# Wide attention: a new split of the eight matmul banks, transposes three heads behind, and a new order of the projection pieces

## The chip, the cores and the metric

The kernel runs on one core of a Trainium2 chip. The metric is the device time of one execution in microseconds (us). The kernel uses the core's TensorE (PE, matmuls), VectorE (DVE), ScalarE (ACT) and GpSimd (POOL), and SyncE (SP) as a queue for DMAs. The engines run side by side, each strictly in the order of its own queue, and wait for each other by semaphores.

## The reference, cut to what matters

Sixteen sequences of 112 tokens with 256 features go through four layers. Each layer is an attention block followed by a feed-forward block; the keys and values come from a context of 375 rows per sequence. Layers 2 and 3 hold the attention that the change is about: 16 heads of 64 features, so that queries, keys and values are 1024 wide (called wide here). Layer 3 has biases, layer 2 has none:

```python
def _L3_xattn_ref(query, key, value, W_Query, ..., B_Output):    # H, D = 16, 64
    q = query @ W_Query + B_Query
    k = key @ W_Key + B_Key
    v = value @ W_Value + B_Value
    q, k, v = (t.reshape(B, L, H, D).transpose(0, 2, 1, 3) for t in (q, k, v))
    scores = jnp.einsum('bhqd,bhkd->bhqk', q, k) / D ** 0.5
    probs = jax.nn.softmax(scores, axis=-1)
    out = jnp.einsum('bhqk,bhkd->bqhd', probs, v).reshape(B, Lq, H * D)
    return out @ W_Output + B_Output
...
x = x + _L2_xattn_ref(_layernorm(x), ctx_1024, ctx_1024, L2_xattn_Wq, ...)
x = x + _L2_ffn_ref(_layernorm(x), ...)
x = x + _L3_xattn_ref(_layernorm(x), ctx_1024, ctx_1024, L3_xattn_W_Query, ...)
x = x + _L3_ffn_ref(_layernorm(x), ...)
```

Layers 0 and 1 and all feed-forward blocks are in the kernel too and are not touched.

## The kernel before, in words

`cross_attention` is called for layer 0 (narrow, heads of 16 features) and for layers 2 and 3 (wide). All of the change is behind the flag `wide`. A wide call takes the sixteen sequences one after another; one sequence is a batch here. Within a batch each engine runs a loop over 16 steps, one for each head h (`heads` of PE at L501, of ACT at L601, of POOL at L644, of DVE at L784).

What PE does in step h, in this order:

1. `scores(b, h)`: two matmuls (L440, L442) into bank `psS[h % 2]`. It waits until ACT's exponential has read that bank for head h-2, and for a first head of a pair also until the keys of the pair are there.
2. `turn` (L465): three transposes of the probabilities of an earlier head, here h-2 (`lag`), into bank `psT[h % 2]`. It waits until POOL has weighed that head (L641) and until ACT has copied the earlier contents of the bank out.
3. `pair_values` (L480), on every even step: twelve matmuls, the probabilities of heads h-4 and h-3 times the values, into a bank `psO`.
4. The pieces that `order` (L147) lists for this step. They are the projections of the next batch, cut up: `K0` to `K7` (keys, 6 matmuls each, L387), `V0` to `V5` (values, 6 each, L394), `Q0`, `Q1` (queries, 16 each, L379), `L0`, `L1` (transposes of the normalised tokens, L372); and `Y0`, `Y1`, the output projection of the batch before (L422, with bias also L425).

All pieces share two banks, the `ring` (banks 6 and 7), in turns: the function `slots` gives each piece the bank that the piece two places before it in the order had, and PE does not start a piece until that earlier one has been taken out of the bank (the first wait in `piece`, L362 on). Who takes a piece out: ACT takes L and V (L566, L580). A K piece is taken by both: ACT writes each of its two halves (L570, two instructions), and for each half DVE then computes the remainder that a rounded number leaves (L691, two instructions); only after the second of these does the piece count as taken. DVE takes Q (L712, with bias L707) and Y (L701).

What ACT does in step h: copy the transposed probabilities out (L595), then the exponential of head h (L607), which waits for DVE's maximum of that head, then its share of the step's pieces.

What DVE does in step h: the maximum of head h over its 375 scores (L749, `head_max`), then small work tied to fixed steps (statistics of the next batch's tokens, their normalisation, the copy of the outputs `divide`, the splits of the queries and, after the pieces of step 8, of the context of the batch after next), and its share of the pieces. The order is written out by hand; nothing is chosen at run time.

What POOL does in step h: the reciprocal of the row sums (L639) and the weighing of the 375 probabilities of each row (L641); once in a batch also the reciprocal root for the normalisation (L633).

SP loads the context of the batch after next once it has been split, and copies the split queries (L332).

Of the kernel before, what the change touches and what calls it, by code (L numbers as in the profile page):

```python
# [55 lines left out]
def before(b, h, d):  # L56

    return (b, h - d) if h >= d else (b + -1, h - d + H)
# [65 lines left out]
def cross_attention(nc, core, name, ctx_in, w, dh, mask=None):  # L124
# [19 lines left out]
    biased = "bk" in w  # L144
    wide = EC > 2
    if wide:
        order = {0: ["V0"], 1: ["K0"], 2: ["V1"], 3: ["K1"], 4: ["V2"], 5: ["K2", "Y0"], 6: ["L0", "L1"],  # L147
                 7: ["Y1"], 8: ["K3"], 9: ["K4", "K5"], 10: ["Q0"], 11: ["V3"], 12: ["Q1"],
                 13: ["K6", "K7"], 14: ["V4"], 15: ["V5"]}
    else:  # L150
        order = {0: ["K0"], 2: ["K1"], 5: ["O0"], 7: ["Y0", "L0", "L1"], 9: ["Q0"], 10: ["V0"],
                 12: ["V1"], 14: ["V2"]}
# [1 line left out]
                    "V0", "V1", "V2", "V3", "V4", "V5"]  # L154
    every = [p for ps in order.values() for p in ps]
    first_pieces = [p for p in first_pieces if p in every]
    lag = 2 if wide else 1
    NB = 4 if wide else 2
    per_batch = {"L": 2, "Q": NQ, "K": EC, "V": NV, "O": 0 if wide else NOT, "Y": NY}

# [1 line left out]
    with ctx:  # L162
# [70 lines left out]
        made = {c: core.counter(f"made_{c}") for c in "LQKVOY"}  # L233
        taken = {c: core.counter(f"taken_{c}") for c in "LQKVOY"}
        nweights = 4 + (4 if biased else 0) + (4 if mask else 0)
        psS, psT, psO, ring = core.bank[0:2], core.bank[2:4], core.bank[4:6], core.bank[6:8]

        def count(piece, b):

# [3 lines left out]
        def pieces_at(h, b_first, b_last):  # L243

            for p in order.get(h, []):
                if p[0] in "OY":
                    if not b_first:
                        yield p, -1
                elif not b_last:
                    yield p, 1  # L250

        def slots(b_first):

            last_two = first_pieces[-2:] if b_first else every[-2:]
            before_ = [(last_two[0], 0), (last_two[1], 0)]
            out, n = {}, 0
            for h in range(H):
                for p, d in pieces_at(h, b_first, False):
                    out[p] = (n % 2, before_[n % 2])
                    before_[n % 2] = (p, d)  # L260
                    n += 1
            assert n % 2 == 0
            return out

        def first_slots():
            out, before_ = {}, [None, None]
            for n, p in enumerate(first_pieces):
                out[p] = (n % 2, before_[n % 2])
                before_[n % 2] = (p, 0)
            assert len(first_pieces) % 2 == 0  # L270
            return out

        def last_slots():
# [22 lines left out]
        with nc.Block() as block:  # L296
# [64 lines left out]
            def _(pe):  # L361
# [95 lines left out]
                def turn(b, h):  # L457

                    if wide:
                        pe.wait_ge(weighed.sem, weighed.at(H * b.n + h + 1))  # L460
                        pe.wait_ge(probsT_ready.sem, probsT_ready.at(H * b.n + h - 1))
                    else:
                        pe.wait_ge(exped.sem, exped.at(H * b.n + h + 1))
                    for j in range(J):
                        ins = pe.transpose(psT[h % 2][0:SJ, j * T:(j + 1) * T],  # L465
                                           probs[h % NB][:, j * SJ:(j + 1) * SJ], core.ident[0:T, 0:T])
                    ins.then_inc(turned.sem, 1)

                def pair_values(b, h):

                    pe.wait_ge(probsT_ready.sem, probsT_ready.at(H * b.n + h + 2))
                    if h == 0:
                        pe.wait_ge(taken["V"].sem, taken["V"].at(NV * b.n + NV))
                    if h % G == 0:

                        pe.wait_ge(o_ready.sem, o_ready.at(NG * b.n + h // G - 1))
                    bank, at = psO[(b.par * NG + h // G) % 2], h % G // 2 * T
                    for j in range(J):
# [20 lines left out]
                def heads(b, b_first, b_last, split_next=True):  # L499
                    where = slots(b_first)  # L500
                    for h in range(H):  # L501
                        scores(b, h)
                        if not (b_first and h < lag):
                            turn(*before(b, h, lag))
                        if wide and h % 2 == 0 and not (b_first and h < 4):
                            pair_values(*before(b, h, 4))
                        if not wide and not (b_first and h < 2):
                            values(*before(b, h, 2))
                        for p, d in pieces_at(h, b_first, b_last):
                            at, (prior, pd) = where[p] if not b_last else last_where[p]  # L510
                            piece(p, b + d, (at, (prior, b + pd)))
# [9 lines left out]

                def tail(b):
                    if wide:
                        turn(b, H - 2)
                        pair_values(b, H - 4)
                        turn(b, H - 1)
                        pair_values(b, H - 2)
                    else:
                        turn(b, H - 1)
                        values(b, H - 2)  # L530
                        values(b, H - 1)
                    where = last_slots()
                    for p in [p for p in every if p[0] in "OY"]:
                        at, (prior, d) = where[p]
                        piece(p, b, (at, (prior, b + d)))


                last_where, prior_ = {}, [(every[-2], 0), (every[-1], 0)]
# [15 lines left out]
            def _(act):  # L554
# [37 lines left out]
                def take_probsT(b, h):  # L592

                    act.wait_ge(turned.sem, turned.at(H * b.n + h + 1))
                    act.activation(probsT[h % NB][:, :, :],  # L595
                                   psT[h % 2][0:SJ, 0:J * T].rearrange("p (j t) -> p j t", t=T), ACT.Copy)\
# [20 lines left out]

                def tail(b):
                    if wide:
                        take_probsT(b, H - 2)  # L620
                        take_probsT(b, H - 1)
# [7 lines left out]
            def _(pool):  # L629
# [13 lines left out]

                def heads(b, b_first, b_last, split_next=True):  # L644
                    for h in range(H):
                        weigh(b, h)
                        if h == 2 and not b_last:
                            rstd(b + 1)

                if wide:  # L650
                    run(heads, rstd, None, lambda b: None, pool)
# [9 lines left out]
            def _(dve):  # L661
# [90 lines left out]
                def take_probsT(b, h):  # L752

                    dve.wait_ge(turned.sem, turned.at(H * b.n + h + 1))
                    dve.tensor_copy(probsT[h % 2][:, :, :],  # L755
                                    psT[h % 2][0:SJ, 0:J * T].rearrange("p (j t) -> p j t", t=T))\
                        .then_inc(probsT_ready.sem, 1)

                def take_o(b, g):

                    dve.wait_ge(pv_done.sem, pv_done.at(H // 2 * b.n + (g + 1) * G // 2))
                    src = psO[(b.par * NG + g) % 2][:, 0:G // 2 * T].rearrange("p (c t) -> p c t", t=T)
# [21 lines left out]
                def heads(b, b_first, b_last, split_next=True):  # L784
                    where = slots(b_first)
                    tails = [p for p in every if p[0] in "OY"]
                    for h in range(H):
                        head_max(b, h)
                        if not wide and not (b_first and h < 1):
                            take_probsT(*before(b, h, 1))  # L790
                        if h == 1 and not b_last:
                            normalise_start(b + 1)
                        if h == 3 and not b_first:
                            divide(b + -1, NG - 1)
                        if h == 4 and not b_last:
                            normalise_end(b + 1)
                        if h == 6 and mask and not b_last:
                            bar(b + 1)
                        if wide and not b_last and h in (12, 14):
                            low_queries(b + 1, (h - 12) // 2)  # L800
                            dve.drain()
                        if NG == 2 and h == 11:
                            divide(b, 0)
                        for p, d in pieces_at(h, b_first, b_last):
                            take(p, b + d, where[p][0] if not b_last else tails.index(p) % 2)
# [1651 lines left out]
```

## Time and profile before

| what | value |
|---|---|
| time, median of 3 runs | 4182.86 us (4180.19 to 4185.95) |
| time of the profiled execution | 4184.96 us |
| its span | 4182.0 us |
| PE matmuls busy | 3506.5 us, 84% of the span |
| DVE, ACT, POOL busy | 1750.9, 1662.0, 1172.1 us (42%, 40%, 28%) |
| mean granted clock of TensorE | 0.915 of 2.4 GHz |

The span is the time from the first to the last instruction in the trace; the execution's own time has 2.96 us more around it. The two wide attention stages lie at about 1888 to 2680 us (layer 2) and 2950 to 3785 us (layer 3). The busy shares are averages over the whole kernel; a stage has to be read by itself. An idle time in brackets at the end of a timeline line is that of the engine just before the instruction, with what ended it.

### The profile page before, as it was taken

How to read it: one execution, taken by the hardware profiler on the slowest of the kernel's cores; microseconds unless marked ns; L12 is line 12 of the kernel's file. 1: busy time of each engine (PE TensorE's matmuls, PEld its weight loads, DVE VectorE, ACT ScalarE, POOL GpSimd, SP SyncE). 2: the span in 40 equal slices, each digit the busy share in tenths (PEclk: the TensorE clock that was granted, in tenths of full speed). 3: DMA queues.
4: the chain of work that ended last, by engine and by line, in shares of the span. 5: the costliest groups of instructions: out<-in, count | busy, mean ns of one | idle time of the engine just before them, and what ended most of it. 6: DMA issues, size and time to landing. Idle time of an engine off the chain costs nothing. (4 is left out here: it accounts for less than half of the span.)

```text
span 4182.0 us, 67176 instructions
## 1 busy us (share of the span) xinstructions
PE 3506.5 (84%) x21502; PEld 2833.4 (68%) x21502; DVE 1750.9 (42%) x3720; ACT 1662.0 (40%) x4553; POOL 1172.1 (28%) x1296
## 2 busy tenths in 40 slices
PE   5999992995988864956999999669599999997999
PEld 4777772884655653645888888558488878875665
DVE  3555552001225640015555555400455555553444
ACT  2333331442225541214655665323355555551111
POOL 0000003002000002023666666410366565661000
PEclk9999995998998977988999999779799999997999
DMA  3000002895110004331111111077211111100001
GB/s 116 12 11 11 11 2 84 307 321 194 46 33 0 0 2 131 120 95 37 26 25 29 32 26 22 11 253 266 82 26 29 25 29 25 25 19 12 23 19 33
DMA packets 171607, 268.94 MB, mean 64 GB/s; under 512 B 94314, under 2 KB 143276, under 8 KB 153644
## 3 DMA queue, kind: packets, MB, share of 16 engines
q1 hardware_dynamic: 163820, 249.20, 19.3%
q0 software_dynamic: 7680, 18.36, 1.7%
q8 instruction: 61, 1.00, 0.1%
q14 instruction: 46, 0.38, 0.0%
HBM read 208.78 MB, written 29.36 MB: 57 GB/s over the span
## 5 line engine op out<-in xcount | busy, mean ns | idle before, releaser
L641 POOL TENSOR_SCALAR L_probs<-L_probs,L_inverse 112x375 f32<-112x375 f32 x512 | 642.6, 1255 | 87.6 <-issue 87.6
L607 ACT ACTIVATE L_probs<-bank,L_negmax 112x375 f32<-112x375 f32 x768 | 439.4, 572 | 490.3 <-DVE L_negmax L749 489.8
L749 DVE TENSOR_REDUCE L_negmax<-bank 112x1 f32<-112x375 f32 x768 | 419.6, 547 | 496.5 <-PE bank L442 271.2
L465 PEld LDWEIGHTS bank<-ident,L_probs 112*125 112x125 f32 x2304 | 359.2, 191 | 178.6 <-issue 54.9
L639 POOL TENSOR_TENSOR L_inverse<-L_sums,neg_one 112x1 f32<-112x1 f32 x512 | 313.9, 613 | 520.1 <-ACT L_probs L607 517.3
L465 PE MATMUL bank<-ident,L_probs 112*125 112x112 f32 x2304 | 384.9, 276 | 68.1 <-POOL L_probs L641 63.5
L595 ACT ACTIVATE L_probsT<-bank 125x336 f32<-125x336 f32 x512 | 231.4, 452 | 290.0 <-PE bank L465 279.9
L691 DVE SCALAR_TENSOR_TENSOR L_keys_hl<-bank,L_bk,L_keys_hl 64x376 fp32r<-64x376 f32 x256 | 155.7, 608 | 124.3 <-ACT L_keys_hl L570 121.3
L480 PE MATMUL bank<-L_probsT,v 125*64 125x112 f32 x3072 | 205.6, 269 | 1.1 <-ACT L_probsT L595 1.1
L454 PE MATMUL bank<-L_kT,L_q 128*112 128x375 f32 x512 | 203.5, 478 | 0.0
L379 PE MATMUL bank<-L_hT,wq 128*128 128x112 f32 x1024 | 156.3, 316 | 51.3 <-DVE L_keys_hl L691 50.3
L440 PE MATMUL bank<-L_keys_hl,L_q_hh 128*112 128x376 f32 x512 | 189.3, 370 | 0.8 <-ACT L_probs L607 0.8
L691 DVE SCALAR_TENSOR_TENSOR L_keys_hl<-bank,L_keys_hl 64x376 fp32r<-64x376 f32 x256 | 140.1, 547 | 113.6 <-ACT L_keys_hl L570 110.7
L379 PEld LDWEIGHTS bank<-L_hT,wq 128*128 128x128 f32 x1024 | 144.0, 225 | 62.7 <-DVE L_keys_hl L691 56.8
L442 PE MATMUL bank<-L_keys_hl,L_q_ll 128*112 128x376 f32 x512 | 174.5, 341 | 0.0
L495 PE MATMUL bank<-L_v,L_probsT 125*112 125x16 f32 x1536 | 172.4, 238 | 0.1
L495 PEld LDWEIGHTS bank<-L_v,L_probsT 125*112 125x112 f32 x1536 | 171.4, 178 | 0.2 <-DVE L_probsT L755 0.2
L480 PEld LDWEIGHTS bank<-L_probsT,v 125*64 125x64 f32 x3072 | 150.2, 137 | 28.9 <-ACT L_probsT L595 1.5
L1394 ACT ACTIVATE L0t_hidden<-bank,L0t_b 128x128 f32<-128x128 f32 x280 | 103.0, 368 | 167.2 <-PE bank L1354 148.5
L387 PE MATMUL bank<-L_ctx_hi,L_wk_hi 128*128 128x376 f32 x512 | 153.3, 381 | 11.2 <-DVE L_keys_hl L691 9.7
L570 ACT ACTIVATE L_keys_hl<-bank,L_bk 64x376 fp32r<-64x376 f32 x256 | 145.7, 569 | 35.5 <-PE bank L387 29.8
L1569 ACT ACTIVATE L3d_silu<-bank 128x448 f32<-128x448 f32 x72 | 39.2, 544 | 301.5 <-PE bank L1533 301.5
(268 smaller groups left out, 7060.7 us busy)
## 6 DMA issues: line engine op xcount, KB each, us to landing
L0t_w<-in_F_w SPq DMA_DIRECT2D x70, 1024.0 KB, 5.2
L2t_w<-in_F_w SPq DMA_DIRECT2D x42, 1024.0 KB, 5.2
L_ctxT<-in_ctxT SPq DMA_DIRECT2D x48, 375.0 KB, 3.4
L1t_w<-in_F_w SPq DMA_DIRECT2D x16, 1024.0 KB, 6.3
L_q_hh<-L_q_hh SPq DMA_DIRECT2D x128, 112.0 KB, 2.4
L_q_ll<-L_q_ll SPq DMA_DIRECT2D x128, 112.0 KB, 2.4
slots_in<-zeros SPq DMA_DIRECT2D x4, 1792.0 KB, 16.5
L1x_ctxT<-in_ctxT SPq DMA_DIRECT2D x16, 375.0 KB, 3.0
```

Of the source, the lines that this page charges most:

```text
L379: ins = pe.matmul(bank[:, (c - 4 * m) * T:(c - 4 * m + 1) * T], wq[:, k, c * P:(c + 1) * P], hT[:, k, :], start=(k == 0), stop=(k == DC - 1))
L440: pe.matmul(psS[h % 2][0:T, 0:SP], q_hh[b.par][:, h, :], keys_hl[b.par][:, h, :], start=True, stop=False)
L454: pe.matmul(psS[h % 2][0:T, 0:S], q[b.par][:, h, :], kT[b.par][:, h * dh // P, :], start=False, stop=True).then_inc(scored.sem, 1)
L465: ins = pe.transpose(psT[h % 2][0:SJ, j * T:(j + 1) * T], probs[h % NB][:, j * SJ:(j + 1) * SJ], core.ident[0:T, 0:T])
L480: ins = pe.matmul(bank[i * dh:(i + 1) * dh, at:at + T], v[b.par][0:SJ, j, (h + i) * dh:(h + i + 1) * dh], probsT[(h + i) % NB][:, j, :], s ...
L495: ins = pe.matmul(bank[0:T, h % G * dh:(h % G + 1) * dh], probsT[h % 2][:, j, :], v[b.par][0:SJ, j, h * dh:(h + 1) * dh], start=(j == 0), ...
L595: act.activation(probsT[h % NB][:, :, :], psT[h % 2][0:SJ, 0:J * T].rearrange("p (j t) -> p j t", t=T), ACT.Copy)\
L607: act.activation(probs[h % NB][:, :], psS[h % 2][0:T, 0:S], ACT.Exp, bias=negmax[b.par][:, h:h + 1], accum_out=sums[b.par][:, h:h + 1]).th ...
L639: pool.tensor_tensor(inverse[b.par][:, h:h + 1], sums[b.par][:, h:h + 1], core.neg_one[0:T, :], ALU.pow)
L641: pool.tensor_scalar(probs[h % NB][:, :], probs[h % NB][:, :], inverse[b.par][:, h:h + 1], None, ALU.mult)\
L691: ins = dve.scalar_tensor_tensor(out=keys_hl[b.par][other, 2 * m + i, :], in0=bank[rows, 0:SP], scalar=bk[rows, m:m + 1] if biased else 0. ...
L749: dve.tensor_reduce(negmax[b.par][:, h:h + 1], psS[h % 2][0:T, 0:S], AX, ALU.max, negate=True).then_inc(maxed.sem, 1)
```

## The change

The eight banks are dealt out anew in the wide case: two for scores as before, one for the transposed probabilities (was two), one for the outputs (was two), and four in the ring. Two of the four, places 2 and 3, hold K pieces alone, in turns by the piece's number; places 0 and 1 are shared by all the other pieces, in turns in the order list. `lag` goes from 2 to 3, so `turn` works on head h-3, and the pair of values is done on odd steps, for heads h-5 and h-4. Because the two banks became one, `turn` now waits until the transposes of the head just before have been copied out, and the first values of an output group wait until the group just before has been copied out. The order list is new. Some of DVE's and POOL's small tasks move: the statistics of the next batch from step 1 to 0, the second `divide` of the last batch from 3 to 4, the normalisation from 4 to 2, the first `divide` from 11 to 12, and POOL's reciprocal root from after head 2 to before head 0. The number of instructions of every kind stays the same.

```diff
     if wide:
-        order = {0: ["V0"], 1: ["K0"], 2: ["V1"], 3: ["K1"], 4: ["V2"], 5: ["K2", "Y0"], 6: ["L0", "L1"],
-                 7: ["Y1"], 8: ["K3"], 9: ["K4", "K5"], 10: ["Q0"], 11: ["V3"], 12: ["Q1"],
-                 13: ["K6", "K7"], 14: ["V4"], 15: ["V5"]}
+        order = {0: ["K0", "K1"], 1: ["K2"], 2: ["K3"], 3: ["L0", "L1", "V0"], 4: ["V1"], 5: ["K4"], 6: ["Y0"],
+                 7: ["V2"], 8: ["Y1"], 9: ["K5"], 10: ["Q0"], 11: ["V3"], 12: ["Q1"], 13: ["V4"],
+                 14: ["K6"], 15: ["V5", "K7"]}
...
-    lag = 2 if wide else 1
+    lag = 3 if wide else 1
...
+        if wide:
+            psS, psT, psO, ring = core.bank[0:2], core.bank[2:3], core.bank[3:4], core.bank[4:8]
+        else:
+            psS, psT, psO, ring = core.bank[0:2], core.bank[2:4], core.bank[4:6], core.bank[6:8]
+
+        def own_bank(p):
+            return wide and p[0] == "K"
...
                 for p, d in pieces_at(h, b_first, False):
+                    m = int(p[1])
+                    if own_bank(p):
+                        out[p] = (2 + m % 2, ("K%d" % ((m - 2) % EC), d if m >= 2 else d - 1))
+                        continue
                     out[p] = (n % 2, before_[n % 2])
...
                     if wide:
                         pe.wait_ge(weighed.sem, weighed.at(H * b.n + h + 1))
-                        pe.wait_ge(probsT_ready.sem, probsT_ready.at(H * b.n + h - 1))
+                        pe.wait_ge(probsT_ready.sem, probsT_ready.at(H * b.n + h))
...
-                        pe.wait_ge(o_ready.sem, o_ready.at(NG * b.n + h // G - 1))
-                    bank, at = psO[(b.par * NG + h // G) % 2], h % G // 2 * T
+                        pe.wait_ge(o_ready.sem, o_ready.at(NG * b.n + h // G))
+                    bank, at = psO[0], h % G // 2 * T
...
-                        if wide and h % 2 == 0 and not (b_first and h < 4):
-                            pair_values(*before(b, h, 4))
+                        if wide and h % 2 == 1 and not (b_first and h < 5):
+                            pair_values(*before(b, h, 5))
...
                     for h in range(H):
+                        if h == 0 and not b_last:
+                            rstd(b + 1)
                         weigh(b, h)
-                        if h == 2 and not b_last:
-                            rstd(b + 1)
...
-                        if h == 1 and not b_last:
+                        if h == (0 if wide else 1) and not b_last:
                             normalise_start(b + 1)
-                        if h == 3 and not b_first:
+                        if h == (4 if wide else 3) and not b_first:
                             divide(b + -1, NG - 1)
-                        if h == 4 and not b_last:
+                        if h == (2 if wide else 4) and not b_last:
                             normalise_end(b + 1)
...
-                        if NG == 2 and h == 11:
+                        if NG == 2 and h == 12:
                             divide(b, 0)
```

The first batch's pieces, made ahead of the loop, follow the same rule of places; the work left after the last head is extended by one head.

## Rows read from the trace of the kernel before

**Rows 1.** Stretch, length, busy PE, PEld, DVE, ACT, POOL (instructions), granted clock, DMA share, GB/s.

```profile
...
1979.00:2590.00 611.00, 572.57 (x4240) 508.24 (x4238) 354.04 (x678) 364.61 (x937) 394.63 (x430) 0.97 0.12 27
2026.07:2072.14 46.07, 42.97 (x328) 37.86 (x326) 27.44 (x53) 28.11 (x72) 30.43 (x34) 1.00 0.13 29
2072.14:2119.40 47.26, 44.34 (x328) 39.52 (x327) 27.06 (x53) 27.98 (x72) 30.24 (x34) 0.96 0.12 28
2103.00:2106.40 3.40, 3.40 (x18) 3.39 (x17) 1.51 (x4) 1.12 (x3) 1.29 (x3) 0.50 0.01 3
2589.40:2633.60 44.20, 42.93 (x328) 37.79 (x327) 26.02 (x51) 28.11 (x72) 30.38 (x33) 1.00 0.10 22
3045.00:3694.00 649.00, 597.22 (x4291) 523.78 (x4290) 368.86 (x678) 383.25 (x936) 393.74 (x430) 0.96 0.12 26
3194.80:3243.20 48.40, 44.27 (x332) 38.63 (x331) 28.60 (x52) 29.60 (x73) 30.48 (x34) 1.00 0.12 27
3693.60:3740.00 46.40, 44.10 (x331) 38.44 (x330) 27.02 (x51) 29.41 (x72) 30.29 (x34) 1.00 0.10 21
...
```

**Rows 2.** Waits, 13 batches of layer 2 (total us, times, longest).

```profile
...
PE bank L379 <- DVE L_keys_hl L691: 22.1, 13, 1.7
PE bank L465 <- POOL L_probs L641: 15.0, 16, 1.1
...
```

**Rows 3.** The same view, 13 batches of layer 3.

```profile
...
PE bank L379 <- DVE L_keys_hl L691: 24.8, 13, 1.9
PE bank L465 <- POOL L_probs L641: 24.0, 31, 1.5
...
```

**Rows 4.** Timeline of PE, third batch of layer 2 (start, duration, instruction).

```profile
...
2030.39 0.33 PE L440 MATMUL bank<-L_keys_hl,L_q_hh 128*112 128x376 f32 x1
...
2030.98 0.59 PE L387 MATMUL bank<-L_ctx_hi,L_wk_hi 128*128 128x376 f32 x2
...
2032.10 0.34 PE L440 MATMUL bank<-L_keys_hl,L_q_hh 128*112 128x376 f32 x1
...
2033.57 0.73 PE L394 MATMUL bank<-L_wv_hi,L_ctx_hi 128*125 128x512 f32 x2
...
2035.07 0.34 PE L440 MATMUL bank<-L_keys_hl,L_q_hh 128*112 128x376 f32 x1
...
2054.09 0.80 PE L480 MATMUL bank<-L_probsT,v 125*64 125x112 f32 x12
2056.58 2.04 PE L379 MATMUL bank<-L_hT,wq 128*128 128x112 f32 x16 [1.69 <-DVE L_keys_hl L691]
...
```

**Rows 5.** Timeline of ACT in the same batch.

```profile
...
2031.60 0.57 ACT L607 ACTIVATE L_probs<-bank,L_negmax 112x375 f32<-112x375 f32 x1
...
2032.30 0.98 ACT L570 ACTIVATE L_keys_hl<-bank 64x376 fp32r<-64x376 f32 x2
...
2034.53 0.58 ACT L607 ACTIVATE L_probs<-bank,L_negmax 112x375 f32<-112x375 f32 x1 [0.77 <-DVE L_negmax L749]
...
2044.76 0.57 ACT L607 ACTIVATE L_probs<-bank,L_negmax 112x375 f32<-112x375 f32 x1
...
2045.39 0.42 ACT L566 ACTIVATE L_hT<-bank 128x112 f32<-128x112 f32 x2
...
2054.35 0.57 ACT L607 ACTIVATE L_probs<-bank,L_negmax 112x375 f32<-112x375 f32 x1 [2.37 <-DVE L_negmax L749]
...
2058.28 0.57 ACT L607 ACTIVATE L_probs<-bank,L_negmax 112x375 f32<-112x375 f32 x1 [0.91 <-DVE L_negmax L749]
...
```

**Rows 6.** Timeline of ACT, third batch of layer 3.

```profile
...
3101.04 1.16 ACT L570 ACTIVATE L_keys_hl<-bank,L_bk 64x376 fp32r<-64x376 f32 x2
...
3103.49 0.57 ACT L607 ACTIVATE L_probs<-bank,L_negmax 112x375 f32<-112x375 f32 x1 [0.81 <-DVE L_negmax L749]
...
3124.69 0.57 ACT L607 ACTIVATE L_probs<-bank,L_negmax 112x375 f32<-112x375 f32 x1 [2.40 <-DVE L_negmax L749]
...
3128.96 0.57 ACT L607 ACTIVATE L_probs<-bank,L_negmax 112x375 f32<-112x375 f32 x1 [0.88 <-DVE L_negmax L749]
...
```

More of the change, by code:

```diff
@@ L235, in cross_attention @@
         nweights = 4 + (4 if biased else 0) + (4 if mask else 0)
-        psS, psT, psO, ring = core.bank[0:2], core.bank[2:4], core.bank[4:6], core.bank[6:8]
+        if wide:
[4 more added lines that the diff above has]
+            return wide and p[0] == "K"
         def count(piece, b):
@@ L252, in slots @@
         def slots(b_first):
-            last_two = first_pieces[-2:] if b_first else every[-2:]
+            last_two = [p for p in (first_pieces if b_first else every) if not own_bank(p)][-2:]
             before_ = [(last_two[0], 0), (last_two[1], 0)]
@@ L265, in first_slots @@
         def first_slots():
-            out, before_ = {}, [None, None]
-            for n, p in enumerate(first_pieces):
+            out, before_, n = {}, [None, None], 0
+            for p in first_pieces:
+                m = int(p[1])
+                if own_bank(p):
+                    out[p] = (2 + m % 2, ("K%d" % (m - 2), 0) if m >= 2 else None)
+                    continue
                 out[p] = (n % 2, before_[n % 2])
                 before_[n % 2] = (p, 0)
-            assert len(first_pieces) % 2 == 0
+                n += 1
+            assert n % 2 == 0
             return out
@@ L464, in turn @@
                     for j in range(J):
-                        ins = pe.transpose(psT[h % 2][0:SJ, j * T:(j + 1) * T],
+                        ins = pe.transpose(psT[h % len(psT)][0:SJ, j * T:(j + 1) * T],
                                            probs[h % NB][:, j * SJ:(j + 1) * SJ], core.ident[0:T, 0:T])
@@ L523, in tail @@
                     if wide:
+                        turn(b, H - 3)
                         turn(b, H - 2)
@@ L535, in tail @@
                         piece(p, b, (at, (prior, b + d)))
-                last_where, prior_ = {}, [(every[-2], 0), (every[-1], 0)]
+                closing = [p for p in every if not own_bank(p)][-2:]
+                last_where, prior_ = {}, [(closing[0], 0), (closing[1], 0)]
                 for n, p in enumerate([p for p in every if p[0] in "OY"]):
@@ L595, in take_probsT @@
                     act.activation(probsT[h % NB][:, :, :],
-                                   psT[h % 2][0:SJ, 0:J * T].rearrange("p (j t) -> p j t", t=T), ACT.Copy)\
+                                   psT[h % len(psT)][0:SJ, 0:J * T].rearrange("p (j t) -> p j t", t=T), ACT.Copy)\
                         .then_inc(probsT_ready.sem, 1)
@@ L619, in tail @@
                     if wide:
-                        take_probsT(b, H - 2)
-                        take_probsT(b, H - 1)
+                        for h in range(H - lag, H):
+                            take_probsT(b, h)
                     where = last_slots()
@@ L755, in take_probsT @@
                     dve.tensor_copy(probsT[h % 2][:, :, :],
-                                    psT[h % 2][0:SJ, 0:J * T].rearrange("p (j t) -> p j t", t=T))\
+                                    psT[h % len(psT)][0:SJ, 0:J * T].rearrange("p (j t) -> p j t", t=T))\
                         .then_inc(probsT_ready.sem, 1)
@@ L761, in take_o @@
                     dve.wait_ge(pv_done.sem, pv_done.at(H // 2 * b.n + (g + 1) * G // 2))
-                    src = psO[(b.par * NG + g) % 2][:, 0:G // 2 * T].rearrange("p (c t) -> p c t", t=T)
+                    src = psO[0][:, 0:G // 2 * T].rearrange("p (c t) -> p c t", t=T)
                     cs = slice(g * G // 2, (g + 1) * G // 2)
```

## The prediction

> **What bounds the kernel now.** I began with the busy shares of the page. TensorE leads with 84%, but that is an average over stages, so I went to the two wide attention stages alone. The busy times by stretch show 13 steady batches of layer 2 in 611.0 us, 47.0 each, with PE busy in 572.57, and 13 of layer 3 in 649.0, 49.9 each [rows 1]. POOL, the next busiest, has 30.4 us of work in a batch of 46 to 47. So no other engine sets the pace by its amount of work; PE does, less what it waits. The waits view names PE's two large waits: Q0 on a DVE key subtraction, once a batch, 1.7 us in layer 2 and 1.9 in layer 3, and the transposes on POOL, up to 1.1 and 1.5 us [rows 2, 3]. PE's timeline shows the first: the values end, and Q0 starts 1.69 us later, when K4 has left its ring bank [rows 4].
>
> Some waits cost twice. The batch from 2026.07 took 46.07 us at full clock. The next took 47.26, and just behind its Q0 wait lies a stretch of 3.4 us with a granted clock of 0.50, that is 1.2 GHz instead of 2.4. So one fall costs about 1.2 us; with PE fully fed it can cost no more than half the stretch, 1.7 [rows 1]. Layer 3 has batches of 48.4 without a fall against 49.9 in the mean.
>
> PE's own work in a batch ("the floor") is the busy 42.97 of an undisturbed batch less about 0.2 for each of its four waits, since a matmul before a wait is counted to its full end where a fed one is overlapped: 42.2 us. Layer 3: 44.27 less five times 0.2, 43.3 [rows 1].
>
> **The change part by part.** No instruction is added or removed, so the floor stays.
>
> *K pieces get two banks of their own.* Q0 and Q1 no longer stand behind K4 and K5, so the 1.7 and 1.9 us waits [rows 2, 3] go. DVE's backlog after the context split remains, but the exponential of head 9 that it delays is needed by PE only at scores(11), and I find it there in time.
>
> *Lag 3.* A weighed head is used one step later, at least 1.7 us more; the waits on POOL were 1.1 and 1.5 at most [rows 2, 3], so they go: 15.0/13 = 1.2 and 24.0/13 = 1.8 us a batch.
>
> *One transposes bank.* turn(h-3) waits for ACT's copy of head h-4, which ACT does before exponential h-1. Normally this is long done. It is late only where ACT stands behind a chain of key pieces (below).
>
> *One output bank.* Values of the second group (step 13) wait for DVE's divide in step 12, behind a maximum and the low query split. By my count it ends just as PE gets there. Bounds 0 to 0.3 us a batch, taken 0: PE has about 2.5 us of other work in between.
>
> *Small tasks of DVE and POOL.* The statistics and the normalisation fit beside ACT's exponential and key copies, where they already lay at steps 1 and 4; the durations of the chain below were read with statistics in them. The queries' splits and SP's copies stay at steps 12 and 14. All counted at nothing; what covers the reciprocal root moved before head 0 is the third step of lag, a step being at least 0.59 + 1.12 = 1.7 us long [rows 4]. Without this cover turn(0) would wait as long as that one small instruction takes.
>
> *The new order.* Here is what is late next. K7 closes step 15, K0 and K1 fill step 0, K2 and K3 follow in steps 1 and 2, and step 3 has L0, L1, V0. The shared places 0 and 1 now go round without K pieces: L0 takes 0, L1 takes 1, V0 takes 0 again. So V0 waits until ACT has copied L0 out. ACT does that in its step 3, behind the exponential of head 3, which needs DVE's maximum of head 3, which stands in DVE's queue behind K3's two subtractions, and these behind ACT's copies of K3, behind exponential 2, and so on back to K7. It is one chain through ACT and DVE, and each link can be read. In layer 2, K piece copied to next exponential: 2032.30 to 2034.53, 2.23 us. Exponential to exponential with one K piece: 2031.60 to 2034.53, 2.93. With two: 2054.35 to 2058.28, 3.93. Exponential to L copy: 2044.76 to 2045.39, 0.63, and L0's part of the 0.42 for both, 0.3 [rows 5]. So from K7 ready to V0 allowed: 2.23 + 3.93 (K0, K1) + 2.93 (K2) + 2.93 (K3) + 0.93 + 0.05 = 13.0. In layer 3 with its biases the links are 2.45 and 4.27 [rows 6], and one K piece takes 2.45 + 0.70 (2031.60 to 2032.30 [rows 5]) = 3.15: 2.45 + 4.27 + 2 x 3.15 + 0.93 + 0.05 = 14.0.
>
> PE's work between the end of K7 and V0, from starts to starts: scores and transposes 0.59, K 1.12, scores, transposes and values 1.47, V 1.50 [rows 4]. Step 0: 0.59 + 2.24; step 1: 1.47 + 1.12; step 2: 0.59 + 1.12; step 3 up to V0: 1.47 + about 0.2 for the Ls. Sum 8.8. PE is through with it 4.4 us (5.4 in layer 3) before V0 may start, counting 0.2 from K7's last matmul to its being ready. After V0 nothing else holds PE up, so the period is
>
> - layer 2: 42.2 - 8.8 + 0.2 + 13.0 = 46.6 us at full clock;
> - layer 3: 43.3 - 8.8 + 0.2 + 14.0 = 48.7 us.
>
> The idle time of about 4 us lies in a few parts: some 0.2 each at K1 and K2 (their bank), 0.7 (layer 3: 1.5) at turn(0), whose bank ACT frees late, and about 3 at V0. It is longer than every wait behind which the clock fell before, so I take one fall a batch. Between 1.2 and 1.7 I take 1.3 for layer 2 and 1.5 for layer 3, where turn(0)'s wait may bring a second fall in some batches. Below this is the case without falls, above it two falls (both rivals).
>
> Sum against the profiled execution, 4184.96 us with a span of 4182.0:
> - layer 2, 13 steady batches: (46.6 + 1.3 - 47.0) x 13 = +11.7
> - layer 3, 13 steady batches: (48.7 + 1.5 - 49.9) x 13 = +3.9
> - batch 14 of each, which has no context split and hence no Q0 wait before, at 44.2 and 46.4 [rows 1]: 47.9 - 44.2 = +3.7 and 50.2 - 46.4 = +3.8
> - first batch, last batch and the pieces ahead: V0 of the first pieces no longer waits for K6's bank, and POOL's backlog at the last batch is smaller; not more than 2 us a stage either way, as one or two waits of the size in [rows 2]; taken -2 each, -4.
>
> Total +19: 4204 in the profile's terms. The median shown is 2.1 below the profiled execution, so 4202 us.
>
> A rule bears on this. The trace has the same gap at Q0 in 13 batches of 13 [rows 2]. The Trainium skill (Perfetto Trace Analysis, Identifying Performance Opportunities) says that a gap repeating on the engine that ought to be saturated can mean that SBUF or PSUM does not suffice for the next tile. Going by it alone, more ring banks would close the gap; that is the third rival below. The row agrees that a bank is what Q0 waits for, but what frees it is a queue on DVE, and there the change adds no room.
>
> **The rivals.**
>
> *The clock holds.* The chain works as I say, but the shorter waits it is made of do not bring the clock down. Price: no 1.3 and 1.5. Layer 2: -0.4 x 13 + 2.4, layer 3: -1.2 x 13 + 2.3, ends -4: about -20, 4163 us, faster. It decides at a fall's cost of 0.6 us averaged over 28 batches, where the total is zero. For it: batches with waits of up to 1.69 ran at clock 1.00 [rows 1, 4]. Against it: V0's wait is nearly twice that.
>
> *Two falls a batch.* turn(0)'s wait brings one and V0's another, PE being slow for longer. Another 1.0 us in each of 28 batches: +28, 4230 us. For it: the two waits of layer 3 before gave two falls in most batches, as its mean of 49.9 against 48.4 suggests. Against it: a part of the second stretch lies in the idle time and costs nothing.
>
> *The banks suffice.* ACT reaches L0 in time and PE never waits: (47.0 - 42.2) x 13 + (49.9 - 43.3) x 13 + 2.0 + 3.1 = 153 us less, 4030. Nothing in the trace supports an ACT that overtakes its own queue; it needs that I misread V0's place.
>
> *The links shrink.* The chain is shorter than read, since ACT and DVE overlap more when both are behind. At 1 us a batch shorter: -28, 4174, no change or a little faster.
>
> **How the numbers follow.** This kernel's measurement can tell about 0.2%, 8.4 us, from no change. Forecast (one fall, +19, own range 4188 to 4218): 0.60. Two falls: 0.13, slower. Clock holds: 0.11, faster. Links shrink, half of it no change and half faster: 0.10. Banks suffice: 0.06, faster. Of the forecast's 0.60 about 0.08 lies within 0.2%. Slower: 0.52 + 0.13 = 0.65. No change: 0.08 + 0.05, and 0.03 from the edge of the first rival: 0.16. Faster: 0.19. The range reaches down to the first rival and up to the second, 4162 to 4230.
>
> **What would show it.** Right: in the waits, L379 behind L691 and L465 behind POOL are gone, and PE L394 waits about 3 us once a batch for ACT L566, 28 times and in both first batches; L465 waits for ACT L595; the steady batch is 47.9 and 50.2 us with a 3.4 us stretch at 0.50 behind V0's wait; batch 14 is no longer shorter than the others. Wrong: no wait at L394, or one below 1 us; steady batches below 46 us; PE waits at L480 for divide, or at L440 for an exponential.

## The result, and the profile after

Measured: 4218.3 us (4215.06 to 4223.59, 4 runs) against 4184.35 of before, a ratio of 1.0084 with a 95% interval of 1.0066 to 1.0101. The change makes the kernel slower by 34 us in these runs. Run again beside the kernel before (`c_after`, 5 runs, 4215.32 us against 4189.61) the ratio is 1.0059 (1.0045 to 1.0073), about 25 us. The forecast was 4202 us, +19, and slower with a chance of 0.65.

These are the busy times of the changed kernel, to be set beside [rows 1], with the same columns: 13 batches of layer 2, one batch of it, a stretch within that batch, 13 batches of layer 3, and a stretch within the second of those:

```profile
...
1992.40:2614.90 622.50, 577.57 (x4240) 512.14 (x4239) 353.70 (x676) 364.44 (x937) 395.41 (x429) 0.96 0.12 27
2137.00:2184.70 47.70, 44.29 (x328) 39.32 (x327) 27.28 (x53) 28.00 (x73) 30.09 (x34) 0.96 0.12 27
2149.60:2153.00 3.40, 3.40 (x12) 2.87 (x11) 1.08 (x2) 1.60 (x4) 0.91 (x2) 0.50 0.00 0
3078.20:3732.60 654.40, 599.62 (x4292) 525.76 (x4291) 366.33 (x677) 383.49 (x937) 394.39 (x429) 0.94 0.12 26
3139.50:3146.30 6.80, 5.47 (x15) 4.55 (x16) 1.59 (x3) 2.57 (x8) 2.19 (x4) 0.50 0.00 0
...
```

A steady batch takes 622.5/13 = 47.9 us in layer 2 (47.0 before) and 654.4/13 = 50.3 in layer 3 (49.9). PE does not have more work than before; what is busy beyond [rows 1] is the same work at half the clock. Each batch of layer 2 now has a stretch like the one at 2149.6. In layer 3 each batch has one unbroken stretch too, which lasts 6.8 us, like the one at 3139.5, in ten batches and 3.4 us in three.

What PE waits for in those batches (total us, times, longest), layer 2 and then layer 3:

```profile
...
PE bank L409 <- ACT L_hT L583: 35.1, 13, 2.7
...
PE bank L480 <- ACT L_probsT L612: 5.4, 13, 0.5
...
PE bank L495 <- DVE L_oT L785: 3.1, 13, 0.4
...
```

```profile
...
PE bank L409 <- ACT L_hT L583: 37.9, 13, 2.9
...
PE bank L480 <- ACT L_probsT L612: 9.4, 13, 0.8
PE bank L402 <- DVE L_keys_hl L708: 6.9, 26, 0.3
...
```

Both waits of [rows 2, 3] are gone. In their place stands one at L409, a V piece, on ACT L583, the copy of L: once a batch, 2.7 us and 2.9 us. PE's timeline shows the place, transposes of head 0, values, L, and then V0:

```profile
...
2143.37 0.33 PE L457 MATMUL bank<-L_keys_hl,L_q_ll 128*112 128x376 f32 x1
2144.11 0.58 PE L480 MATMUL bank<-ident,L_probs 112*125 112x112 f32 x3 [0.41 <-ACT L_probsT L612]
2144.61 0.80 PE L495 MATMUL bank<-L_probsT,v 125*64 125x112 f32 x12
2145.34 0.43 PE L387 MATMUL bank<-ident,L_normed 112*128 112x112 f32 x2
2148.48 0.73 PE L409 MATMUL bank<-L_wv_hi,L_ctx_hi 128*125 128x512 f32 x2 [2.71 <-ACT L_hT L583]
...
```

The stretch at half the clock begins 1.1 us after this V0 has started. In layer 3 it begins earlier, while PE still waits for V0:

```profile
...
3140.82 1.21 PE L409 MATMUL bank<-L_wv_hi,L_ctx_hi 128*125 128x512 f32 x2 [2.92 <-ACT L_hT L583]
...
```

And this is ACT before that V0 of layer 2: K7's copy, four exponentials, L's copy. The starts are what is to be read:

```profile
...
2135.89 0.98 ACT L587 ACTIVATE L_keys_hl<-bank 64x376 fp32r<-64x376 f32 x2 [0.43 <-PE bank L402]
...
2138.12 0.57 ACT L624 ACTIVATE L_probs<-bank,L_negmax 112x375 f32<-112x375 f32 x1 [0.77 <-DVE L_negmax L766]
...
2142.05 0.57 ACT L624 ACTIVATE L_probs<-bank,L_negmax 112x375 f32<-112x375 f32 x1 [0.91 <-DVE L_negmax L766]
...
2144.83 0.57 ACT L624 ACTIVATE L_probs<-bank,L_negmax 112x375 f32<-112x375 f32 x1 [0.78 <-DVE L_negmax L766]
...
2147.61 0.57 ACT L624 ACTIVATE L_probs<-bank,L_negmax 112x375 f32<-112x375 f32 x1 [0.78 <-DVE L_negmax L766]
...
2148.17 0.41 ACT L583 ACTIVATE L_hT<-bank 128x112 f32<-128x112 f32 x2
...
```

The links, from one start to the next, are 2.23, 3.93, 2.78 and 2.78 us, where [rows 5] gave 2.23, 3.93 and 2.93. From the end of ACT's copy of the last K piece to the next exponential, ACT only copies one set of transposes and waits for DVE's maximum, four times over; nothing on PE is in this path. V0 may start at 2148.48.

### The profile page after: what moved, and what is told of

The parts are those of the page before. It is cut to its first block and busy times, and to the rows that moved or that the text cites. A ratio compares the mean times of both kernels' runs of the same rounds, so it can differ in the third digit from the quotient of the medians.

```text
span 4221.8 us, 67006 instructions
## 1 busy us (share of the span) xinstructions
PE 3521.3 (83%) x21502; PEld 2850.0 (68%) x21502; DVE 1747.5 (41%) x3720; ACT 1662.1 (39%) x4553; POOL 1172.7 (28%) x1296
## 5 line engine op out<-in xcount | busy, mean ns | idle before, releaser
L409 PE MATMUL bank<-L_wv_hi,L_ctx_hi 128*125 128x512 f32 x384 | 158.0, 497 | 83.8 <-ACT L_hT L583 83.8
L495 PE MATMUL bank<-L_probsT,v 125*64 125x112 f32 x3072 | 205.9, 269 | 4.9 <-DVE L_oT L785 3.1
L597 ACT ACTIVATE v<-bank 125x512 f32<-125x512 f32 x192 | 114.5, 596 | 204.8 <-PE bank L409 204.8
L495 PEld LDWEIGHTS bank<-L_probsT,v 125*64 125x64 f32 x3072 | 150.6, 137 | 34.8 <-DVE L_oT L785 4.9
L1371 PE MATMUL bank<-L0t_xT,L0t_w 128*128 128x128 f32 x1120 | 140.2, 286 | 30.8 <-DMA L0t_b<-in_F_b 30.7
L1371 PEld LDWEIGHTS bank<-L0t_xT,L0t_w 128*128 128x128 f32 x1120 | 136.6, 201 | 39.0 <-issue 38.2
```

The source lines that it names most:

```text
L495: ins = pe.matmul(bank[i * dh:(i + 1) * dh, at:at + T], v[b.par][0:SJ, j, (h + i) * dh:(h + i + 1) * dh], probsT[(h + i) % NB][:, j, :], s ...
L1371: ins = pe.matmul(psH[f % 4][:, 0:tile], w1[t.par][:, k, f * P:(f + 1) * P], xT[:, k, :], start=(k == 0), stop=(k == DC - 1))
```

## The experiments

Each profile can be cut into stages at ACT's table loads. Times in us; the steady batch is the mean of batches 1 to 13 (the first is 0), from one head's maximum to the same head's in the next batch. A stretch of 6.8 us at 1.2 GHz counts as two of 3.4. The ratios given with the experiments are to the kernel before run beside each of them, whose median was 4187.5 to 4191.1 us and not the 4184 of the first line; small differences are better read from the stages:

| kernel | median | layer 2: stage, batch | layer 3: stage, batch | feed-forward of layer 0 | 3.4 us stretches at 1.2 GHz in the 26 batches |
|---|---|---|---|---|---|
| before | 4184 | 790.4, 46.96 | 840.0, 49.91 | 333.9 | 26 |
| after | 4218 | 805.0, 47.89 | 847.2, 50.34 | 345.5 | 37 |
| c_before | 4184 | 790.5, 46.96 | 840.6, 49.90 | 336.0 | 26 |
| c_after | 4215 | 805.2, 47.90 | 845.9, 50.40 | 343.7 | 37 |
| e1_l_later | 4065 | 736.4, 43.27 | 768.2, 45.19 | 342.7 | 0 |
| e7_v0_first | 4144 | 776.4, 45.89 | 810.9, 47.73 | 345.0 | 9 |
| e2_k3_later | 4154 | 776.8, 45.73 | 816.6, 48.52 | 340.7 | 16 |
| e8_fill | 4162 | 780.5, 46.26 | 815.2, 48.20 | 343.9 | 0 |
| e3_old_order | 4071 | 736.5, 43.35 | 768.8, 45.27 | 341.7 | 0 |
| e5_lag_only | 4111 | 753.1, 44.40 | 801.1, 47.48 | 342.1 | 12 |
| e4_spread | 4074 | 735.8, 43.28 | 772.8, 45.68 | 339.8 | 4 |
| e6_k5_later | 4091 | 746.4, 44.22 | 779.5, 45.86 | 337.5 | 1 |
| p1_pad | 4183 | 790.8, 46.95 | 837.0, 49.90 | 339.7 | 26 |

**Controls: `c_before`, `c_after`, `p1_pad`.** The first two are the kernels unchanged. The third is the kernel before with

```diff
+            pool.memset(core.neg_one[:, :], -1.0)
+            pool.drain()
             pool.memset(core.neg_one[:, :], -1.0)
```

> The kernel before, unchanged, as a control. In the two profiles so far only about 22 us of the change's 34 lie in the two wide attention stages (805.1 against 790.4 us, and 847.2 against 840.0); 18 us of the profiled executions lie in the feed-forward stages of layers 0 and 2, which the change doesn't touch (345.5 against 333.9, and 277.0 against 271.1). Theory 'chance': these stages vary by about 10 us from one execution to another, so this one may have anything from 330 to 346 in the first. Theory 'the new program makes them slower': this one again has 334 and 271, within 2 us.

> The changed kernel, unchanged, beside the control. Ratio to before 1.008. Theory 'chance': its feed-forward stages come out somewhere else than 345.5 and 277.0, and the ratio goes by the attention stages alone, about 1.005 to 1.006. Theory 'the new program makes them slower': 345 and 277 again, ratio 1.008. In both, the attention stages repeat within 1 us: 805 and 847.

> The kernel before with one drain and one more tiny memset of GpSimd at the very start, which changes nothing that the stages do, but every other instruction's place in the program. In the profiles so far layer 0's feed-forward stage takes 333.9 and 336.0 us in the kernel before, 339.8 to 345.5 in the seven profiles of the changed programs, all with the same work there. Theory 'any other program does it': 340 or more here too, the kernel some 8 us slower than before. Rival 'chance': anything, 334 included; rival 'it belongs to the change': 334 to 336.

Ratios to before: 0.9989 (0.9976 to 1.0003), 1.0059 (1.0045 to 1.0073), 0.9986 (0.9973 to 0.9999). The attention stages of the two kernels repeat within 1.3 us, with the padding within 4. The untouched feed-forward stage does not: 333.9 and 336.0 in the kernel before, 343.7 and 345.5 in the changed one, but 339.7 with the padding, which as a whole is not slower, and 337.5 to 345.0 in the others. So 20 to 22 us of the change's loss are its own (805.2 - 790.5 + 845.9 - 840.6 = 20.0 in the controls); the rest of each pair's difference lies in stages that do the same work. What makes them differ is not shown. Against a cost of the change itself stands the padded kernel before, at 339.7; against chance alone stands that the kernel before, unpadded, had the two lowest values of all in its two profiles. One padding was tried, so a part that goes with the program's layout stays open.

**`e1_l_later`: V0 no longer behind the Ls.**

```diff
-        3: ["L0", "L1", "V0"], ... 6: ["Y0"], 7: ["V2"], 8: ["Y1"],
+        3: ["V0"],             ... 6: ["Y0", "L0"], 7: ["L1", "V2"], 8: ["Y1"],
```

> The changed kernel with L0 moved from step 3 to step 6 and L1 to step 7, so that V0 in step 3 has V4 before it in its bank, taken long ago. Nothing else. Theory 'V0 waits for L0 at the end of ACT's chain': PE's 2.7 to 2.9 us wait at V0 goes and with it the fall of the clock; what remains is some 0.2 each at K1 and K2 and 0.7 (1.5 in layer 3) at the transposes: steady batches of 43.6 us in layer 2 (47.8 now) and 45.7 in layer 3 (50.4), about 4095 us in all. Rival 'the single banks for transposes and outputs and the third step of lag cost it': the wait moves elsewhere, to scores or transposes, batches within 1 us of 47.8 and 50.4, about 4205 us or more. Rival 'the clock falls anyway': batches near 45 and 47, 4130 us.

Measured 4065.05 us, a ratio of 0.9698 (0.9683 to 0.9713): 150 us less than the changed kernel, by two pieces of 0.2 us moved. Busy times and PE's waits in layer 2:

```profile
...
1984.10:2546.60 562.50, 552.90 (x4240) 493.32 (x4239) 353.32 (x678) 359.81 (x937) 394.18 (x430) 1.00 0.13 30
2995.70:3583.10 587.40, 570.65 (x4292) 500.18 (x4291) 365.14 (x676) 379.53 (x937) 393.56 (x429) 1.00 0.13 28
...
```

```profile
...
PE bank L480 <- ACT L_probsT L612: 5.4, 13, 0.5
...
PE bank L495 <- DVE L_oT L785: 3.0, 13, 0.4
...
```

The clock is at 1.00 in both stretches, the wait at L409 is gone, and nothing took its place: 0.4 us a batch at the transposes. The chain through ACT and DVE is still there (its work is the same), but PE no longer meets its end. The batches came out within 0.6 us of the expectation; both rivals fall. In both stages this kernel is within 1 us of `e3_old_order` below, which has the order of before: the whole loss by the new order is these two pieces, and the rest of it, taken together, neither gains nor costs.

**`e7_v0_first`: another piece before the same end.**

```diff
-        3: ["L0", "L1", "V0"],
+        3: ["V0", "L0", "L1"],
```

> The changed kernel with V0 ahead of L0 and L1 in step 3, nothing else. By the places, V0 now follows V4 and starts at once, but L1 follows V0 and waits until ACT has copied V0 out, at the end of the same chain as L0 was, 0.3 us later. Theory 'the end of ACT's chain is what counts, whichever piece stands before it': the wait moves from L409 to L1's transposes (L372's place), at 1.7 us in place of 2.8, since V0's 1.5 us now lie ahead of it; batches of 45.5 (layer 2) at full clock, 46.5 with a fall, and 47.8 to 49 in layer 3; about 4180 us. Rival 'the Ls are the trouble because they wait for the normalisation': V0 gone ahead leaves no wait over 0.5, 43.5 and 45.5, 4070 us.

Measured 4143.96, ratio 0.9890 (0.9874 to 0.9907). PE's waits in layer 2:

```profile
...
PE bank L387 <- ACT v L597: 22.3, 13, 1.7
...
PE bank L480 <- ACT L_probsT L612: 5.4, 13, 0.5
...
```

As expected the wait moved to L1 (L387), on ACT's copy of V0, at 22.3/13 = 1.7 us. The batch of 45.89 lies inside 45.5 to 46.5, that of layer 3, 47.73, just below its 47.8. The clock fell in only 9 of 26 batches. In all it was 36 us faster than the 4180 expected, but most of that is a slip in the expectation's total: its own batches, 13 of each layer, lie 18 to 46 us below those of before, which from 4189.61 gives 4144 to 4172. What counts is not L but how soon a shared place is asked for again while ACT is behind.

**`e2_k3_later`: a shorter chain.**

```diff
-        2: ["K3"], 3: ["L0", "L1", "V0"], 4: ["V1"],
+                   3: ["L0", "L1", "V0"], 4: ["V1", "K3"],
```

> The changed kernel with K3 moved from step 2 to step 4, behind V1. L0, L1, V0 stay in step 3. Theory 'the chain of key pieces through ACT and DVE is the length that counts': the chain to L0 loses one link of 2.93 (3.15) us but keeps a maximum and an exponential, the normalisation now standing in it, about 1.2; PE loses 1.12 of work ahead of V0. V0's wait falls from 2.9 to 1.5 us, batches at full clock of 46.0 in layer 2 and 47.9 in layer 3 (46.6 and 48.7 now), some of them without a fall of the clock; in all 4180 to 4205 us. Rival 'V0 waits for something else, L's transposes or normalisation': V0's wait stays at 2.7 or more and batches at 47.8 and 50.4, 4215 us.

Measured 4153.95, ratio 0.9915 (0.9895 to 0.9936), better than the 4180 expected at best. PE's waits in layer 2:

```profile
...
PE bank L409 <- ACT L_hT L583: 10.7, 13, 0.8
PE bank L480 <- ACT L_probsT L612: 9.8, 13, 0.8
...
PE bank L455 <- ACT L_probs L624: 5.8, 13, 0.5
...
```

V0's wait fell from 2.7 to 0.8, not 1.5. The clock fell in only 3 of 13 batches of layer 2, and still in 10 of layer 3, where V0's wait is 0.8 too and the transposes' 0.9. The direction is the theory's; the size was missed for two reasons, which the trace shows. The link of the step without a key piece takes 0.90 us and not 1.2, and on the way to V0 PE now waits 0.8 us at the transposes and 0.5 at scores, which leaves less for V0. In ACT's timeline the link is from the first of these to the second:

```profile
...
2129.28 0.57 ACT L624 ACTIVATE L_probs<-bank,L_negmax 112x375 f32<-112x375 f32 x1 [0.78 <-DVE L_negmax L766]
...
2130.18 0.57 ACT L624 ACTIVATE L_probs<-bank,L_negmax 112x375 f32<-112x375 f32 x1
...
```

**`e8_fill`: the wait kept, PE's idleness taken away.**

```diff
+                            if wide and p == "V0":
+                                pe.wait_ge(exped.sem, exped.at(H * b.n + h))
+                                for _ in range(14):
+                                    pe.matmul(psS[0][0:T, 0:SP], q_hh[b.par][:, h, :], keys_hl[b.par][:, h, :],
+                                              start=True, stop=True)
```

> The changed kernel with 14 more matmuls in step 3, between L1 and V0: head 3's score product once more, into the score bank of head 2 once ACT has read it, where scores(4) overwrites it. They are work for nothing, 14 x 0.17 = 2.4 us, laid into the 2.7 to 2.9 us that PE waits there anyway. So the chain through ACT and DVE stays as it is and only PE's idle time goes. Theory 'the clock falls because of this idle time, and the fall costs 1.6 us of the batch': no stretch at 1.2 GHz in the steady batches of layer 2, 46.2 to 46.3 us each in place of 47.9; 48.4 to 48.8 in layer 3 in place of 50.4, where the transposes' wait before it may still bring a fall; about 45 us less in all, 4170. Rival 'the chain itself is all of it, the fall is hidden': batches stay at 47.8 and 50.3, 4215.

Measured 4162.5, ratio 0.9925 (0.9899 to 0.9951). PE's waits in layer 2, and a stretch of the layer's 13 batches:

```profile
...
PE bank L480 <- ACT L_probsT L617: 5.4, 13, 0.5
...
PE bank L495 <- DVE L_oT L790: 3.3, 13, 0.4
PE bank L409 <- ACT L_hT L588: 3.2, 13, 0.3
...
```

```profile
...
1988.00:2589.40 601.40, 588.21 (x4422) 525.07 (x4421) 353.60 (x677) 365.89 (x937) 395.99 (x430) 1.00 0.12 28
...
```

More work, less time: 14 useless matmuls a batch take the batch from 47.9 to 46.3 and from 50.4 to 48.2 us, with no fall left. So a stretch of 3.4 us costs 1.6 us a batch here, and the longer ones of layer 3 bring its mean to 2.1 (50.3 or 50.4 less 48.2). About 55 us of the changed kernel's attention stages are this clock (805.2 - 780.5 + 845.9 - 815.2). What the chain costs by itself is the difference from e8 to e1, 3.0 us a batch in either layer.

**`e3_old_order` and `e5_lag_only`: what banks and lag are worth.** The first is the changed kernel with the order of before (K1 and V1 exchanged), the second the kernel before, with its old banks, this order and the third step of lag, which also moves the two `divide` one step later.

```diff
 e3 and e5:
-        order = {0: ["V0"], 1: ["K0"], 2: ["V1"], 3: ["K1"], ...
+        order = {0: ["V0"], 1: ["K0"], 2: ["K1"], 3: ["V1"], ...
 e5, in the kernel before:
-    lag = 2 if wide else 1
+    lag = 3 if wide else 1
```

> The changed kernel with its new banks, its third step of lag and its small tasks, but with the order of the pieces of before; only V1 and K1 change places (K1 in step 2, V1 in step 3), since with the third step of lag the values of the last pair are read up to step 3. Theory 'the loss is the order's alone, banks and lag are a gain': no wait at Q0 behind a key subtraction, none of 1 us on POOL, steady batches of about 43 us in layer 2 and 44.5 in layer 3, about 4060 us. Rival 'banks and lag gain nothing, moving the Ls away from V0 made the 119 us': 46 and 49 us or more, 4160 us or more.

> The kernel before with nothing but the third step of lag: its old banks (two for transposes, two for outputs, a ring of two) and its old order, K1 and V1 exchanged as the lag demands, the two divides one step later. Theory 'lag and banks take away one wait each': the wait on POOL goes, 1.2 us a batch in layer 2 and 1.8 in layer 3 with the falls it brought there; Q0's wait of 1.7 to 1.9 behind K4's subtraction stays, with a fall of the clock: batches of 45.3 and 46.9, about 4115 us. Rival 'the two waits are one (a batch makes up for the shorter one at the other)': Q0's wait grows by what the other loses, 47 and 49.5, 4175 us.

Measured 4071.46, ratio 0.9733 (0.9706 to 0.9761), and 4110.8, ratio 0.9821 (0.9793 to 0.9848). e3 came out 11 us above its expectation, far from its rival. PE's waits of e5 in layer 2 and of e3 in layer 2:

```profile
...
PE bank L379 <- DVE L_keys_hl L692: 26.1, 13, 2.0
...
```

```profile
...
PE bank L480 <- ACT L_probsT L612: 9.5, 13, 0.8
...
PE bank L495 <- DVE L_oT L785: 1.7, 5, 0.4
...
```

The third step of lag takes POOL's wait away and leaves Q0's, now 2.0 us (2.2 in layer 3), so the second wait did not take up more than 0.3 of what the first lost. The banks then take Q0's wait too. By stages, lag is worth 76 us (790.4 - 753.1 + 840.0 - 801.1), the banks another 49 (753.1 - 736.5 + 801.1 - 768.8), and the new order costs 147 (805.0 - 736.5 + 847.2 - 768.8). The first share holds the exchange of K1 and V1 with it, and the second the small tasks that the change moves (statistics, normalisation, reciprocal root); no run parts these.

e5 also missed in a way that bears on the clock. It was expected to fall behind Q0's wait in both layers. In layer 2 it did in no batch, though the wait had grown from 1.7 to 2.0 us, behind which it fell in 10 of 13 batches of the kernel before; in layer 3, with 2.2 us, it fell in 12. So the batch was 44.40 where 45.3 was expected, and 47.48 where 46.9 was. The length of the one wait does not decide whether the clock falls; what does is not shown here.

**`e4_spread` and `e6_k5_later`: attempts at the rest.** e4 is the changed kernel with the order {0: V0, 1: K0, 2: K1, 3: K2, 4: V1, 5: K3, 6: Y0 L0, 7: L1 K4, 8: Y1 V2, then as the change}, and in step 12 `divide` ahead of `low_queries`. e6 is e3 with

```diff
-                 7: ["Y1"], 8: ["K3"], 9: ["K4", "K5"], 10: ["Q0"],
+                 7: ["Y1"], 8: ["K3"], 9: ["K4"], 10: ["K5", "Q0"],
```

> A version meant to be faster than all so far: new banks and lag, the Ls in steps 6 and 7, and the key pieces spread out (no step holds two, K0 to K3 in steps 1, 2, 3, 5, V0 in step 0, K4 in 7, V2 in 8), and the copy of the first output group ahead of the low query split in step 12. Theory 'links of 2.9 to 3.2 us for a key piece against PE's 1.7 to 2.6 a step': the waits of 0.2 to 0.7 that are left at K1, K2 and at the transposes go, and so does the 0.25 at the values of the second group; batches of 42.6 in layer 2 and 44.2 in layer 3 (43.3 and 45.2 with only the Ls moved), about 4045 us. Rival 'what is left is not waits but PE's floor': 43.3 and 45.2 stay, 4065.

> The order of before with the new banks and lag (as e3_old_order), K5 moved from step 9 to the front of step 10, so that no step but 13 holds two key pieces. In e3's trace one wait of 0.7 to 1.1 us a batch is left at the transposes of step 10 or 11, whose bank ACT frees late because it has two key pieces to copy behind the exponential that DVE's context split delays. Theory: it halves, batches of 43.0 and 44.8 (43.35 and 45.27 now), 10 us less than e3, about 4055. Rival 'DVE is the one behind, the sum of its work there doesn't change': the wait stays, moved by a step, 4065.

Measured 4073.57, ratio 0.9727 (0.9702 to 0.9752), and 4091.19, ratio 0.9769 (0.9752 to 0.9786). Both missed. PE's waits in layer 2, e4 and then e6:

```profile
...
PE bank L495 <- DVE L_oT L785: 9.1, 13, 0.7
...
PE bank L480 <- ACT L_probsT L612: 4.9, 13, 0.5
...
```

```profile
...
PE bank L495 <- DVE L_oT L785: 21.0, 13, 1.8
...
```

e4's batches were 43.28 and 45.68 us (42.6 and 44.2 expected), e6's 44.22 and 45.86 (43.0 and 44.8). In both, the wait at the transposes shrank and one at L495 grew, the first values of an output group on DVE's copy of the group before. In e4 this is the copy of step 4, which stands behind K2's subtractions, as DVE's timeline has it, and then PE's:

```profile
...
2121.71 1.11 DVE L708 SCALAR_TENSOR_TENSOR L_keys_hl<-bank,L_keys_hl 64x376 fp32r<-64x376 f32 x2 [1.09 <-ACT L_keys_hl L587]
2122.84 0.55 DVE L766 TENSOR_REDUCE L_negmax<-bank 112x1 f32<-112x375 f32 x1
2123.31 0.61 DVE L785 COPY L_oT<-bank 128x448 f32<-128x448 f32 x1
...
```

```profile
...
2123.98 0.80 PE L495 MATMUL bank<-L_probsT,v 125*64 125x112 f32 x12 [0.69 <-DVE L_oT L785]
...
```

In e6, DVE's timeline has K5's subtractions in step 10, from 2139.64 on, and behind them Q0's copy, two maxima, the split of the queries and only then the copy of the outputs, at 2145.14, while PE waits 1.66 us for it. With one output bank such a copy is on PE's path as soon as a key piece delays it, and that is what I had left out of both expectations. That two output banks would take this wait away was not tried with either order. e1_l_later has the lowest median, 3.0% below before; e3 cannot be told from it by the stages.

## Why the prediction was right

**The end of ACT's chain at V0: right, place and size.** Sum of links forecast 13.0 us; measured from 2135.89 to 2148.48 it is 12.6. The two links with one key piece were 0.15 shorter each than the one read from [rows 5], and L's copy ended 0.1 sooner. In layer 3 these two links were 3.00 us each, where 3.15 was taken. PE's wait was forecast at about 3 us and is 2.7 and 2.9. e1 and e7 show that it is this end and not another.

**The cost of a fall: the step's size was low.** I took 1.3 and 1.5 us from the difference of two batches in [rows 1]. e8 shows 1.6 in layer 2 and a mean of 2.1 in layer 3. In layer 2 that is near the bound of 1.7; that PE has no other large wait behind V0, at which the lost time could be made up, fits this but was not tested. The two errors, 0.3 to 0.5 us less at full clock (46.3 and 48.2 in e8, forecast 46.6 and 48.7) and 0.3 to 0.6 more for the clock, cancel: batches of 47.9 (forecast 47.9) and 50.3 (50.2). That the batches fit to 0.1 us is luck, then, though the mechanism and both parts of it are right within 0.6. The rival with two falls a batch was half true in layer 3: the clock is down twice as long in ten of 13 batches, at 0.6 us more than the 1.5 taken, but in one stretch, which begins in V0's wait. None begins between turn(0)'s wait and V0's, as the rival had it, and e8, which keeps that wait at 0.7 us, has no fall.

**Batch 14:** 47.6 and 50.7 us in the trace, forecast 47.9 and 50.2. **The ends:** the first batch became slower, 45.4 against 43.4 and 46.7 against 45.0, where -2 a stage was taken. V0 waits 2.7 us in the first batch too. The prediction's own list of signs has this wait, but its sum gives it no price. The last batch with what follows it became 2.1 and 3.4 us shorter, more than I allowed, and the pieces ahead 0.7 and 0.8. In all about -3 where -4 was taken: the total fits because these errors cancel as well.

**What goes:** the waits on POOL and at Q0 are gone, as forecast. **Single banks:** 0.4 us a batch at the transposes in layer 2 (5.4/13) and 0.7 in layer 3, where 0.7 and 1.5 were forecast; 0.2 at the first values, taken at 0 with a bound of 0.3.

**The sum:** +19 forecast, +22 in the attention stages of the first pair of profiles and +20 in the second. The measured 34 and 25 us have the rest in stages that do the same work, where profiles of one work differ by 10 us. **The rivals:** that the clock holds would have given 4163; e8, which holds it up, ran at 4162.5. This close agreement is luck: in the attention stages alone e8 is 35 us below before, where that rival has 20, and other stages make up the difference. The fall's cost at which that rival's total is zero is 0.7 us (20/28) and not 0.6, which changes no chance by much. "The banks suffice" was wrong for this order and nearly right for another: e1's 4065 lies 35 us above its 4030.

The gap at Q0 bears on the rule that the prediction cites from the Trainium skill (Perfetto Trace Analysis, Identifying Performance Opportunities), that a repeating gap can mean too little PSUM. The traces agree with it: 2.0 us a batch with a ring of two in e5, none with the ring of four in e3, which differs by the small tasks too. It did not help the changed kernel, whose order opened a larger gap at V0.

## What to carry to other kernels

When pieces share buffers in turns, look for the shortest distance between two of them in the order, and ask which engine must free the first and how far that engine is behind by then; here two pieces of 0.2 us in one step cost 147 us (the attention stages of the changed kernel against e1). Add up the chain of an engine pair that hands the same piece back and forth (copy, subtract, maximum, exponential: 2.8 us, with biases 3.0) and compare it with the engine it feeds (1.7 to 2.6 us a step) before putting such pieces in a row. A change of several parts can hold a gain of 3% and lose it: undo the parts one by one before the whole is thrown away. And when a forecast fits, compare its parts too: here two errors of up to 0.6 us a batch hid each other.

## What the runs showed of the hardware

Filling PE's idle time with 14 useless matmuls a batch made the kernel faster, 4162.5 against 4215.3 us, because the granted clock stayed at 1.00. An idle time of 1.7 us at Q0 brought a stretch at 1.2 GHz in 10 of 13 batches (before, layer 2), one of 2.0 us at the same place in none (e5, layer 2), one of 2.2 in 12 (e5, layer 3). The feed-forward stage of layer 0, which runs before the change and has the same instructions, took 333.9 to 345.5 us in thirteen profiles.
